# A routed-expert transformer layer on one core: projections two chunks ahead of the scores, scores and values of a chunk in one step, half of the shared expert behind the loop

## The edit

The projections of chunks 0 and 1 are made ahead of the loop. In step s of 8, TensorE scores chunk s, projects chunk s + 2, makes the output projection of s - 1, counts the picks of s - 2, weighs chunk s, and turns s - 1 and makes its router logits. Gates and down projection of the shared expert are taken out of that order: chunks 0 to 3 are done at set steps, chunks 4 to 7 behind the loop. For that the transposed activations have a ring of four buffers and every chunk keeps its own normalised rows, in the place where the shared expert's sum goes later. The spreading of the softmax weights (expand) moves from GpSimd to ScalarE. VectorE's routing of a chunk is cut in two (rank_groups, then pick one step later), the reads and writes of the sync queue are put in a new order, and the padding of the regions is dealt out anew: 8, 15 and 9 in place of 10, 10 and 12 for ScalarE's, the sync and GpSimd's queue.

```diff
+RING = 4
+GATES_AT = {0: 2, 1: 4, 2: 6, 3: 7}
+DOWN_AT = {0: 3, 1: 5, 2: 7, 3: 8}
...
-FILL_ACT, FILL_SP = 10, 20
+FILL_ACT, FILL_SP = 8, 23
...
-        x1 = [over(prod, 3072 + i * 1024, TPC, DM) for i in range(2)]
-        x1T_sb = over(prod, 5120, KC, CT)
+        x1T = [over(wd_sb, 7168, KC, CT)] + [over(prod, 3328 + i * 1024, KC, CT) for i in range(RING - 1)]
...
+        x1 = [over(sx, b * TPC * DM, TPC, DM) for b in range(CH)]
...
-            for s in range(CH + 2):
-                a, p, q = s, s - 1, s - 2
-                if s == CH:
+            write_slots(q_slots, QT, 0, 2, S["q_wr"])
+            write_slots(k_slots, KT, 0, 4, S["k_wr"])
+            read_q(0)
+            read_k(0)
+            write_v(0)
+            load_xT(2)
+            write_slots(q_slots, QT, 1, 2, S["q_wr"])
+            write_slots(k_slots, KT, 1, 4, S["k_wr"])
+            write_v(1)
+            load_xT(3)
+            for s in range(CH + 1):
+                a = s + 2
+                if chunk(s):
+                    read_v(s)
+                if chunk(s - 1):
+                    write_o(s - 1)
+                    read_o(s - 1)
+                if chunk(s):
+                    load_x(s)
+                if chunk(s + 1):
+                    read_q(s + 1)
+                    read_k(s + 1)
+                if chunk(a):
+                    write_slots(q_slots, QT, a, 2, S["q_wr"])
+                    write_slots(k_slots, KT, a, 4, S["k_wr"])
+                    write_v(a)
+                    if chunk(a + 2):
+                        load_xT(a + 2)
+                if s == CH - 2:
                     sp.wait_ge(S["v_wr"], 64 * CH)
                     sp.wait_ge(S["proj_ready"], 6 * CH)
                     sp.dma_start(wd_sb[:, 0:WD_EARLY * DM], wd[:, 0:WD_EARLY * DM]).then_inc(S["big_w"], 16)
-                    sp.wait_ge(S["s_ready"], 2 * CH)
-                    width = GU_EARLY * KC * 2 * EI
-                    sp.dma_start(wgu_sb[:, 0:width], wgu[:, 0:width]).then_inc(S["big_w"], 16)
-                if chunk(q):
-                    write_o(q)
-                if chunk(p):
-                    read_v(p)
-                if chunk(q):
-                    read_o(q)
-                    load_x(q)
-                if chunk(a):
-                    write_slots(q_slots, QT, a, 2, S["q_wr"])
-                    write_slots(k_slots, KT, a, 4, S["k_wr"])
-                    read_q(a)
-                    read_k(a)
-                    write_v(a)
-                    if chunk(a + 2):
-                        load_xT(a + 2)
+            sp.wait_ge(S["s_ready"], 2 * CH)
+            width = GU_EARLY * KC * 2 * EI
+            sp.dma_start(wgu_sb[:, 0:width], wgu[:, 0:width]).then_inc(S["big_w"], 16)
             sp.wait_ge(S["o_ready"], 2 * CH)
             sp.wait_ge(S["o_rd"], 32 * CH)
             half = (GU_EARLY + 10) * KC * 2 * EI
             sp.dma_start(wgu_sb[:, width:half], wgu[:, width:half]).then_inc(S["big_w"], 16)
             sp.dma_start(wgu_sb[:, half:], wgu[:, half:]).then_inc(S["big_w"], 16)
             sp.wait_ge(S["y_ready"], 2 * CH)
+            sp.wait_ge(S["gu_ready"], 2 * (RING + 1))
             sp.dma_start(wd_sb[:, WD_EARLY * DM:NE * DM], wd[:, WD_EARLY * DM:NE * DM])\
                 .then_inc(S["big_w"], 16)
...
-            for s in range(CH + 4):
-                p, b, e = s - 1, s - 3, s - 4
-                if chunk(p):
-                    for hf in range(HALF):
-                        expand(p, hf)
-                if chunk(b):
-                    invert(b)
-                if chunk(e):
-                    scatter_rows(e)
+            for s in range(CH + 2):
+                if chunk(s - 1):
+                    invert(s - 1)
+                if chunk(s - 2):
+                    scatter_rows(s - 2)
 
...
+            def expand(p, hf):
+                act.wait_ge(S["pT"], 2 * p + hf + 1)
+                if p:
+                    act.wait_ge(S["o_ready"], 2 * p - 1 + hf)
+                for t2 in range(QB):
+                    act.activation(PTx[:, hf, :, t2 * NH:(t2 + 1) * NH],
+                                   PT[:, hf, :].rearrange("p (i m) -> p i m", m=NH),
+                                   ACT.Copy, scale=t2_mask[:, t2:t2 + 1]).then_inc(S["ptx_ready"], 1)
...
-            def shared_inputs(b):
+            def router_inputs(b):
                 for k in range(KC):
                     act.wait_ge(S["x1T_ps"], KC * b + k + 1)
-                    if b:
-                        act.wait_ge(S["gu_ready"], 2 * b)
-                    act.activation(x1T_sb[:, k, :], banks[2 + k][:, :], ACT.Copy).then_inc(S["x1T_copied"], 1)
+                    if b >= RING:
+                        act.wait_ge(S["gu_ready"], 2 * (b - RING + 1))
+                    act.activation(x1T[b % RING][:, k, :], banks[turn_bank(b) + k][:, :], ACT.Copy)\
+                        .then_inc(S["x1T_copied"], 1)
                 act.wait_ge(S["logits_ready"], b + 1)
                 if b:
                     act.wait_ge(S["onehot_ready"], b)
...
+                act.activation(eneg[:, :], banks[7][:, 0:TPC * NE], ACT.Exp, scale=-1.0)\
+                    .then_inc(S["eneg_ready"], 1)
+
+            def half_tanh(n, f):
+                act.wait_ge(S["gu_ready"], 2 * n + f + 1)
+                if n:
+                    act.wait_ge(S["hs_ready"], 2 * n - 1 + f)
+                act.activation(th[:, f, :], banks[GB[f]][:, :], ACT.Tanh, scale=0.5).then_inc(S["th_ready"], 1)
+
+            act.wait_ge(S["masks"], 4)
+            for a in range(2):
+                for j in range(6):
+                    evacuate(a, j)
+            for s in range(CH):
+                if chunk(s + 2):
+                    evacuate(s + 2, 0)
+                exponents(s, 0)
+                if chunk(s + 2):
+                    evacuate(s + 2, 1)
+                exponents(s, 1)
+                if chunk(s + 2):
+                    for j in range(2, 5):
+                        evacuate(s + 2, j)
+                expand(s, 0)
+                if chunk(s + 2):
+                    evacuate(s + 2, 5)
+                expand(s, 1)
+                if chunk(s - 2):
+                    stage_rows(s - 2, range(TPC))
+                copy_o(s)
+                if chunk(s - 1):
+                    router_inputs(s - 1)
+                for n, at in GATES_AT.items():
+                    if at == s:
+                        half_tanh(n, 0)
+                        half_tanh(n, 1)
+            stage_rows(CH - 2, range(2))
+            half_tanh(4, 0)
+            router_inputs(CH - 1)
+            half_tanh(4, 1)
+            stage_rows(CH - 2, range(2, TPC))
+            half_tanh(5, 0)
+            stage_rows(CH - 1, range(TPC))
+            half_tanh(5, 1)
+            for n in range(6, CH):
+                half_tanh(n, 0)
+                half_tanh(n, 1)
...
-                pe.wait_ge(S["evac"], 6 * min(b + 3, CH))
+                pe.wait_ge(S["evac"], 6 * min(b + 4, CH))
                 if b:
-                    pe.wait_ge(S["hs_ready"], 2 * b)
+                    pe.wait_ge(S["res_ready"], 2 * b)
+                if gates_before(b + 1):
+                    pe.wait_ge(S["hs_ready"], 2 * gates_before(b + 1))
...
+                if p:
                     pe.wait_ge(S["qk_shift"], 2 * p)
-                if p >= 3:
-                    pe.wait_ge(S["hs_ready"], 2 * (p - 2) - 1)
+                if p >= 2:
+                    pe.wait_ge(S["x1T_copied"], KC * (p - 1))
+                if gates_before(p):
+                    pe.wait_ge(S["hs_ready"], 2 * gates_before(p) - 1)
...
+            def shared_down(n):
+                pe.wait_ge(S["hs_ready"], 2 * (n + 1))
+                if n:
+                    pe.wait_ge(S["sx_ready"], 2 * n)
+                if n in DOWN_AT:
+                    pe.wait_ge(S["o_copied"], 2 * DOWN_AT[n])
+                else:
+                    pe.wait_ge(S["x1T_copied"], KC * CH)
...
-                if a >= 3:
-                    pe.wait_ge(S["res_ready"], 2 * (a - 2))
+                if a >= 4:
+                    pe.wait_ge(S["res_ready"], 2 * (a - 3))
+                if gates_before(a - 2):
+                    pe.wait_ge(S["hs_ready"], 2 * gates_before(a - 2))
...
-                e = p - 3
+                if downs_until(p):
+                    pe.wait_ge(S["sx_ready"], 2 * downs_until(p))
                 for hf in range(HALF):
                     pe.wait_ge(S["ptx_ready"], 4 * p + 2 * (hf + 1))
                     if p:
                         pe.wait_ge(S["o_copied"], 2 * p - 1 + hf)
-                    if chunk(e) and hf == 0:
-                        pe.wait_ge(S["rk"], RK * e + 1)
...
-                pe.wait_ge(S["evac"], 6 * min(b + 4, CH))
-                for f in range(2):
-                    for u in range(2):
-                        at = u * SHI + f * P
-                        for k in range(KC):
```

(233 more changed lines are left out.)

41 lines of the change are left out of this document (6 added, 35 removed).

## The program it belongs to

```python
Q, K, V = (x @ W.T).reshape(b, s, h, hd)   # each with its own W
scores = jnp.einsum('bshd,bstd->bsht', Q, K) / math.sqrt(hd)
out = jnp.einsum('bsht,bstd->bshd', softmax(scores), V).reshape(b, s, dm) @ Wfc.T
x = layernorm(x + out)
...
topk_idx, topk_w = route(x)                # sigmoid, bias, 2 of 4 groups, top 4, weights normalised, times 2.5
expert = (silu(x @ gate_w[e].T) * (x @ up_w[e].T)) @ down_w[e].T
mixed = (expert[topk_idx] * topk_w).sum()
shared = (silu(x @ shared_gate_w.T) * (x @ shared_up_w.T)) @ shared_down_w.T
x = layernorm(x + mixed + shared)
```

## Where the time went without the edit

| what | before |
|---|---|
| time, median of 3 runs | 807.76 us |
| the profiled execution, its own time / its span | 807.01 us / 805.4 us |
| TensorE busy | 597.5 us (74%) |
| VectorE / ScalarE / GpSimd busy | 386.0 / 234.7 / 346.6 us |
| TensorE busy in the 40 us from 420 to 460 us | 0.00 us |
| granted TensorE clock from 460 to 600 us, the expert loop | 0.97 |
| DMA, mean over the span | 168 GB/s |

### One profiled run, no edit

The page is one execution under the profiler, slowest core; times in us unless marked ns, Lnnn a source line. Parts: engine busy times, 40 slices in busy tenths (PEclk is TensorE's granted clock), DMA queues, the critical chain, the costliest instruction groups (busy, mean ns, idle before and its releaser), DMA issues.

```text
span 805.4 us, 16465 instructions
## 1 busy us (share of the span) xinstructions
PE 597.5 (74%) x4916; PEld 453.6 (56%) x4917; DVE 386.0 (48%) x1285; ACT 234.7 (29%) x490; POOL 346.6 (43%) x346
## 2 busy tenths in 40 slices
PE   6683999595996956776730099888888888884894
PEld 2352575362846545464420098677676767774683
DVE  2341474572826466555550055454445454552674
ACT  2220315051321404132120044434334343443023
POOL 3140316356362635544637235454544545454021
PEclk9986999898897988788875589999999999999798
DMA  7957738448190976284315444344444344442996
GB/s 233 218 142 183 186 78 243 128 126 242 62 263 22 267 245 247 87 303 159 139 54 188 141 114 134 122 126 124 126 124 126 119 123 137 127 143 79 397 413 233
DMA packets 124956, 135.34 MB, mean 168 GB/s; under 512 B 77288, under 2 KB 105967, under 8 KB 124272
## 3 DMA queue, kind: packets, MB, share of 16 engines
q1 hardware_dynamic: 105424, 92.95, 39.8%
q0 software_dynamic: 13248, 35.72, 11.7%
q10 hardware_dynamic: 6240, 6.09, 2.2%
HBM read 74.79 MB, written 60.96 MB: 169 GB/s over the span
## 4 chain that ended last, share of the span: by engine, by line
PE 38%; another core or an unknown queue 21%; issue 12%; DVE 9%; DMA 8%; ACT 5%; SPq 3%; POOLq 2%; POOL 1%; DVEq 1%; ACTq 0%
PE bank L631 35%; DMA wgu_sb<-pick_rows 3%; DVE prod L1144 2%; PE bank L790 1%; DVE prod L1150 1%; ACT prod L582 1%; ACT prod L599 1%; POOL expert_rows L448 1%; DMA k_slots<-wd_sb 1%; DMA q_slots<-wd_sb 1%; ACT prod L547 1%; POOLq L248 1%; SPq L297 1%; ACT prod L590 1%
## 5 line engine op out<-in xcount | busy, mean ns | idle before, releaser
L470 POOL DMA_INDIRECT pick_rows<-prod,ids x136 | 138.3, 1017 | 149.7 <-DVE ids L1127 87.5
L448 POOL DMA_INDIRECT expert_rows<-stage,pos x128 | 125.9, 983 | 67.2 <-issue 38.4
L631 PE MATMUL bank<-prod 128*128 128x128 f32 x1088 | 137.5, 280 | 12.4 <-DVE prod L1120 6.5
L631 PEld LDWEIGHTS bank<-prod 128*128 128x128 f32 x1088 | 128.6, 194 | 19.9 <-issue 17.3
L439 POOL TENSOR_SCALAR wgu_sb<-wgu_sb,t_mask 128x512 f32<-128x512 f32 x32 | 49.8, 1565 | 157.4 <-DVE wgu_sb L912 157.4
L631 PE MATMUL bank<-wgu_sb 128*32 128x64 f32 x2048 | 64.2, 296 | 62.9 <-DVE hsT L948 36.0
L631 PEld LDWEIGHTS bank<-wgu_sb 128*32 128x32 f32 x2048 | 60.8, 139 | 70.7 <-issue 70.6
L631 PE MATMUL bank<-wd_sb,wqkv_sb 128*128 128x512 f32 x192 | 86.5, 608 | 7.2 <-DMA wqkv_sb<-in_wqkv 6.4
L790 PE MATMUL bank<-ident,prod 128*128 128x128 f32 x272 | 44.5, 288 | 53.3 <-DMA prod<-expert_rows 50.6
L631 PE MATMUL bank<-wd_sb,prod 128*128 x272 | 72.6, 390 | 14.3 <-DVE prod L1150 14.3
L1120 DVE COPY prod<-wgu_sb 128x512 f32 x136 | 56.1, 453 | 55.2 <-issue 53.3
(11 more groups left out here) (136 smaller groups left out, 750.1 us busy)
## 6 DMA issues: line engine op xcount, KB each, us to landing
prod<-expert_rows SPq DMA_DIRECT2D x136, 132.0 KB
wgu_sb<-pick_rows SPq DMA_DIRECT2D x32, 512.0 KB, 13.1
wgu_sb<-in_wgu SPq DMA_DIRECT2D x2, 2560.0 KB
wd_sb<-in_xT SPq DMA_DIRECT2D x8, 512.0 KB
q_slots<-wd_sb SPq DMA_DIRECT2D x16, 256.0 KB
k_slots<-wd_sb SPq DMA_DIRECT2D x16, 256.0 KB
wgu_sb<-q_slots SPq DMA_DIRECT2D x16, 256.0 KB
wgu_sb<-k_slots SPq DMA_DIRECT2D x64, 64.0 KB
```

What stands on the lines that cost most here:

```text
L448: pool.indirect_dma_start(xs, bass.IndirectOffsetOnAxis(ap=pos[:, i, k:k + 1], axis=0), stage[:, i, k, :], None, bounds_check=XROWS - 1, o ...
L470: pool.indirect_dma_start(z, bass.IndirectOffsetOnAxis(ap=ids[par][:, j:j + 1], axis=0), y_sb[par][:, j, :], None, bounds_check=TOPK * NTO ...
L631: return pe.matmul(dst, lhsT, rhs, start=(k == 0), stop=(k == n - 1))
```

## Measured

Change in run time: +3.6%.

The change makes the kernel slower: 839.31 us (median of 10 runs, 832.52 to 842.72) against 809.19 us (median of 10), a ratio of 1.0356 with a 95% interval of 1.0319 to 1.0393. The profiled execution has a span of 839.7 us, 34.3 us more than the 805.4 us before.

The account below looks back on a forecast made before the run. No engine was taken as full mid-attention; steps were bounded by TensorE's about 33 us and the DMA's 30 us, plus some waits. Savings of 42 + 10 - 6 = 46 us gave about 762 us, range 738 to 792.

Parts of the forecast that it names:

- the two waits in the old step: Mid attention stage, between projection and gates: 6.25 and 9.79 us, read as layout round trips, softmax and normalisation, mostly coverable.
- Five steps of 38 us instead of 46.5: Attention loop: each full step estimated at 38 us, 8.5 less, over five full steps 42 us less.
- Drain 10 us shorter: Loop end up to the last output projection: scores and values of a chunk share one step, about 10 us less.
- start 6 us longer: Loop start: V of chunk 0 is read behind the writes of chunk 1, costing about 6 us.
- Shared expert of four chunks into the idle 40 us before the experts: Gates, 8.0 us a chunk, leave the steps for the end, where TensorE does nothing for 40 us.
- The way named for a slower end: One-queue layout traffic blocks, or late shared expert delays experts: steps stay 46 us, time 820 us; chance of slower 0.09.

## Afterwards

### Why the prediction was wrong

Forecast were 762 us and a chance of 0.88 for faster; measured were 839.31 us against 809.19.

The main cause is that the new order puts TensorE's small matmuls beside GpSimd's scatter. While GpSimd executes indirect copies, a group of 128 small matmuls takes 14.4 to 22.7 us in place of about 4, and in the new order six of the 16 groups start in such a stretch, about 91 us too much. With the scatter left out, the last output projection of the changed kernel started at 310.33 us in place of 406.05, 95.7 us earlier. The old order had the scatter beside the projection and the gates, and the same omission brought its last output projection forward by only 47.2 us.

The step that failed is the reading of the two waits in the old step, 6.25 and 9.79 us (16.0 in sum) that the trace puts down to something unknown. I took them for layout round trips, softmax and normalisation that could be covered by other matmuls. With the scatter left out of the old kernel both waits are gone from its chain, and the step is 37.06 us in place of 46.46, with TensorE busy for 36.27 of it. So the waits came with the scatter and not with the layout. The step fell by 9.4 us and not by 16.0, since work of TensorE that had run beside the waits, the gates above all, then stands in the chain itself.

The trace before held a sign of it. The scatter of this step runs from 223.42 to 243.69 us. The first wait (229.99 to 236.24) lies within it and the second (236.28 to 246.07) ends just behind it; the gates' matmuls do not follow the waits but run within them, from 231.85 to 240.66. GpSimd's last copy of this scatter, and behind it the instruction of ScalarE that ends the second wait:

```profile
242.72 0.97 POOL L448 DMA_INDIRECT expert_rows<-stage,pos  x1 [0.30 <-issue]
```

```profile
246.09 1.09 ACT L556 ACTIVATE th<-bank 128x512 f32<-128x512 f32 x2 [9.55 <-remote]
```

ScalarE goes on 2.4 us behind the end of the scatter, as late as the small matmuls of the changed kernel do (238.13 against 235.71). The reordering did not cover this cost but moved it, to the small matmuls of the scores and the weighing.

The other terms, one by one:

- Five steps of 38 us instead of 46.5, 42 us less: the seven steps from first to last output projection became 49.5 us longer (340.3 against 290.8). Without the scatter they take 244.48 us, 46.3 us below the old kernel with it. The size of the term fits by luck: the 46.3 us are the scatter's absence and not the order's work, since the old order without scatter has the same 244.54.
- Drain 10 us shorter, start 6 us longer, 4 us less in sum: the first output projection started 17.3 us earlier (65.78 against 83.08), with seven steps behind it in either order, so the two terms together were better than forecast. What each was worth alone is not shown.
- Shared expert of four chunks into the idle 40 us before the experts: it fitted nearly. From the last output projection to the experts the time went from 86.9 to 89.7 us, and the experts and the last stage took 343.9 in place of 344.7.
- The way named for a slower end, queued layout traffic that blocks or a late shared expert, gave the sign but was not what happened: without the scatter the steps average 34.9 us (244.48 / 7) with all layout traffic still in one queue.

One added wait took back the loss. With the scatter held back until the scores three chunks on were done, so that it ran beside the projection, the changed kernel took 802.29 us, 0.9930 of the kernel before (0.9891 to 0.9968), although two weighings were still caught for 15.5 and 22.6 us. What the order itself gains is small: without scatter its first output projection comes 16.3 us earlier, and its steps are no shorter. Whether the old order would gain as much from a scatter held back was not run.

The forecast's sum has no term for the scatter beside the loop's other work. GpSimd's own 20 us of scatter a step did fit into every step; what it did to the other engines was left out without a reason.

### What to carry to other kernels

When small matmuls show a long idle time by "issue" that no engine ends, look at what the other engines run in that stretch, and put indirect copies of GpSimd beside few large instructions rather than many small ones. A wait without a known releaser need not be latency that a deeper pipeline hides: before it is counted as a gain, ask which engine's work fills exactly that stretch, and leave that work out once to see. An added wait on an engine that has slack can be worth more (37.0 us here) than the reordering that it corrects (16.3 us without a scatter).

### What the runs showed of the hardware

While GpSimd executes a chunk's 16 indirect copies, small matmuls come through in bursts about 0.7 us or two or three times that apart. The rows need not move: with every row out of bounds and the DMA engines 3% busy, the last output projection of the changed kernel started at 408.01 us, with 32-byte rows at 408.76, with full rows at 406.05, without the instructions at 310.33. Large matmuls do not show it: the 16 gate matmuls of 512 columns took 7.11 us with the scatter beside them, and 7.11 us in the old kernel without a scatter. The first 34 to 66 small matmuls of a group still run at full speed; perhaps these were already on their way, which no run tests. Then come bursts, from 6 down to 1 a period. VectorE shows it too. The rows are from the kernel before, late in a scatter; in the changed kernel, early in a scatter, the same instructions follow each other at 0.14 to 0.26 us (220.10 to 221.01 us):

```profile
240.46 0.23 DVE L977 TENSOR_TENSOR ties<-gscore 128x64 f32<-128x64 f32 x1 [0.91 <-DVE gscore L972]
240.61 0.22 DVE L978 TENSOR_TENSOR beats<-gscore 128x64 f32<-128x64 f32 x1
241.17 0.23 DVE L980 TENSOR_TENSOR ties<-ties,lower 128x64 f32<-128x64 f32 x1 [0.34 <-DVE beats L978]
241.88 0.23 DVE L984 TENSOR_TENSOR beats<-beats,ties 128x64 f32<-128x64 f32 x1 [0.49 <-DVE ties L980]
243.27 0.22 DVE L988 TENSOR_REDUCE grank<-beats 128x16 f32<-128x64 f32 x1 [1.16 <-DVE beats L984]
```

Two come at 240.46 and 240.61, the next at 241.17 and 241.88, 0.71 us after one another, and the last 1.39 us later. Which part of the chip holds the instructions back (their supply, the signals between engines, or something else) is not shown by any run here. The granted clock is no explanation. It was 0.60 of full speed on average from 225.4 to 238.1 us of the changed kernel, between its two levels of 1.2 and 2.4 GHz; but with the scatter left out, a group at the lower level throughout (0.50 from 148.46 to 152.23 us) took 3.77 us, not 17.2. The experts' loop runs indirect copies too, four in a row, with TensorE busy for 121.69 of the 140 us from 460 to 600 us of the kernel before; whether they cost anything there is not shown.

The Trainium skill, in "SBUF — State Buffer", section "Who interferes with whom", says of SBUF's ports that "PE and ACT never wait on anyone". No run here shows a port as the cause, and the page's sentence is about ports alone; but the group of 17.2 us beside a scatter shows that TensorE's small matmuls can be held up while GpSimd works. The Trainium skill, in "DMA: Bandwidth & Descriptors", section "SWDGE vs HWDGE vs iDMA", says that the descriptors of a copy issued from GpSimd are computed by GpSimd's own cores. The trace agrees as far as it goes: each of the 16 copies occupies GpSimd for about 0.98 us whether its rows have 1,056 bytes or are dropped.
